# Two of four layer norms from a sum of squares on ScalarE, with centred weights and a new instruction order

## The edit

The weights W of the third layer with its bias, and W2 with its bias of the fourth, are centred over the output features (`centre_tail`, once, on VectorE). Each term added to a normed x then has mean zero over the features, so the last two norms (n = 2 and 3) use the mean of the squares as variance and subtract no mean. ScalarE computes it (`squared`), GpSimd adds the epsilon and takes the power, and the scaling is one factor. `centre` goes. The orders of all engines and the bank table are laid out anew, and the warm-up matmuls are 24 instead of 28.

```diff
-WARM_UPS = (12, 10, 2, 2, 1, 1,)
+WARM_UPS = (12, 2, 5, 1, 3, 1,)
...
 sync:
-        load_qk_weights:0 load_turned:0 load_qk_weights:0.1 load_attention_weights:0 load_turned:1 load_group:0
-        load_gru_weights:0 load_adj:0 load_group:2 load_group:1 load_turned:2 load_adj:1 load_tail_weights:0
+        load_turned:0 load_qk_weights:0.1 load_qk_weights:0 load_attention_weights:0 load_turned:1 load_tail_weights:0
+        load_group:0 load_turned:2 load_adj:0 load_gru_weights:0 load_adj:1 load_group:1 load_group:3 load_adj:2
...
 vector, opening:
+        make_ones:0.1 maxes:0.4 maxes:0.5 maxes:0.6 maxes:0.7 centre_tail:0 lower_queries:0.1 weigh:0.0 maxes:1.0
...
 vector, end:
-        statistics:3.1 add_gru:3.1 shifted:2.2 statistics:3.5 norm1_last:3 add_last:1 norm1_last:3.1 statistics:1.3
-        second_hidden:3 second_hidden:3.1 add_second:3 statistics:3.2 add_last:2 add_second:3.1 statistics:2.3
-        norm2_last:3 statistics:3.6 norm2_last:3.1 add_last:3 statistics:3.3 norm_and_finish:3 add_last:3.1
-        statistics:3.7 norm_and_finish:3.1
+        add_last:0 add_gru:3 statistics:3.1 add_gru:3.1 statistics:3.5 norm1_last:3 add_last:1 second_hidden:3
+        add_second:3 norm1_last:3.1 add_last:2 norm2_last:3 second_hidden:3.1 add_second:3.1 add_last:3 norm2_last:3.1
+        norm_and_finish:3 add_last:3.1 norm_and_finish:3.1
...
 inverse_deviation (GpSimd):
+                if n >= 2:
+                    link(pool.tensor_tensor(var_eps[n][t][:, gs], mean_square[n][t][:, gs], ln_eps[:, gs], ALU.add))
                 pool.tensor_tensor(rstd[n][t][:, gs], var_eps[n][t][:, gs], power[:, gs], ALU.pow).then_inc(done, 1)
...
-            def centre(t, _):
-                pool.wait_ge(var_sb[3].sem, var_sb[3].after(t))
-                pool.tensor_tensor(x[t][:], x[t][:], mean_var[3][t][:, :, 0:1].to_broadcast([P, G, P]),
-                                   ALU.subtract).then_inc(centred_sb.sem, 1)
...
+            def squared(t, i):
+
+                k, n = divmod(i, 4)
+                gs, cols = after_gru(t, k)
+                act.wait_ge(t_sb[n].sem, t_sb[n].after(t, k + 1))
+                for g in range(gs.start, gs.stop):
+                    ins = act.activation(squares[t][:, g], x[t][:, g], ACT.Square, scale=P ** -0.5,
+                                         accum_out=mean_square[n][t][:, g:g + 1])
+                ins.then_inc(var_sb[n].sem, 1)
...
             def norm2(t, half):
-                normed(t, 2, half)
+                act.wait_ge(rstd_sb[2].sem, rstd_sb[2].after(t))
+                for g in range(half * G // 2, (half + 1) * G // 2):
+                    act.activation(x[t][:, g], x[t][:, g], ACT.Copy, scale=rstd[2][t][:, g:g + 1]).then_inc(ln_sb[2].sem, 1)
...
+            def centre_tail(t, _):
+
+                dve.wait_ge(tail_loaded, 16)
+                three = w_tail[:, 0:3 * P].rearrange("p (k o) -> p k o", k=3)
+                dve.reduce_sum(tail_means[:, 0:3], three, AX_X)
+                link(dve.reduce_sum(tail_means[:, 3:5], w32, AX_X))
+                link(dve.tensor_scalar(tail_means[:], tail_means[:], 1.0 / P, None, ALU.mult))
+                dve.tensor_tensor(three, three, tail_means[:, 0:3].unsqueeze(2).to_broadcast([P, 3, P]),
+                                  ALU.subtract).then_inc(tail_centred, 1)
+                dve.tensor_tensor(w32, w32, tail_means[:, 3:5].unsqueeze(2).to_broadcast([P, 2, P]),
+                                  ALU.subtract).then_inc(tail_centred, 1)
...
             def norm_last(t, n, k):
...
-                    ins = dve.tensor_scalar(x[t][:, g], x[t][:, g], mean_var[n][t][:, g, 0:1], rstd[n][t][:, g:g + 1],
-                                            ALU.subtract, ALU.mult)
+                    ins = dve.tensor_scalar(x[t][:, g], x[t][:, g], rstd[n][t][:, g:g + 1], None, ALU.mult)
```

More of the change, by code:

```diff
@@ new lines @@
+        weigh_in_place:2.0 weigh_in_place:2.1 weigh_in_place:2.2 weigh_in_place:2.3 state_low:0.0 inverse_deviation:1
+        inverse_deviation:1.4 inverse_deviation:2 inverse_root_degree:1 state_low:1.0 inverse_root_degree:2
+        inverse_deviation:2.4 weigh_in_place:3.0 weigh_in_place:3.1 state_low:0.1 state_low:2.0 weigh_in_place:3.2
+        weigh_in_place:3.3 state_low:1.1 with_own_state:0 scale_rows:0 first_residual:3 state_low:2.1
+        inverse_deviation:3 inverse_deviation:3.4 state_low:3.0 state_low:0.2 with_own_state:1 state_low:1.2
@@ new lines @@
+        without_diagonal:3 with_own_state:2 state_low:3.1 scale_rows:1 state_low:2.2 with_own_state:3 state_low:0.3
+        inverse_root_degree:3 state_low:1.3 state_low:3.2 state_low:2.3 state_low:0.4 state_low:1.4 state_low:3.3
+        scale_rows:2 scale_rows:3 state_low:2.4 inverse_deviation:0.1 state_low:3.4 inverse_deviation:1.1
+        inverse_deviation:0.2 inverse_deviation:2.1 last_residual:0 inverse_deviation:1.2 inverse_deviation:2.2
+        last_residual:1 inverse_deviation:3.1 inverse_deviation:0.3 last_norm:0 last_residual:2 inverse_deviation:3.5
@@ L104 @@
[L104 to L107, removed]
+        queries:0.0 queries:0.1 values:0 exps:0.0 exps:0.1 queries:1.0 keys:1.0 queries:1.1 exps:0.2 exps:0.3
@@ new lines @@
+        raise_adj:0 keys:1.1 queries:2.0 heads_out:0.0 exps:0.4 exps:0.5 exps:0.6 input_weights:0 keys:2.0
+        input_weights:0.1 exps:0.7 input_weights:0.2 queries:2.1 input_weights:0.3 exps:1.0 exps:1.1 exps:1.2 exps:1.3
+        raise_adj:1 values:1 input_weights:0.4 heads_out:0.1 exps:1.4 exps:1.5 exps:1.6 keys:2.1 attended:0 exps:1.7
+        raise_adj:2 values:2 attended:0.1 heads_out:1.0 raise_adj:3 queries:3.0 high_weights:0 keys:3.0 norm0:0
+        first_rows_high:0 heads_out:1.1 keys:3.1 queries:3.1 exps:2.0 exps:2.1 exps:2.2 exps:2.3 norm0:0.1 values:3
@@ new lines @@
+        exps:2.4 exps:2.5 exps:2.6 exps:2.7 first_state:0 heads_out:2.0 attended:1 first_rows_high:0.1 first_state:0.1
+        state_high:0 attended:1.1 heads_out:2.1 sums_high:0 hidden_half:0 reset_gate:0 attended:2 norm0:1
+        first_rows_high:1 attended:2.1 norm0:1.1 first_state:1 first_rows_high:1.1 first_state:1.1 update_gate:0
+        state_high:1 sums_high:1 norm0:2 first_rows_high:2 candidate:0 exps:3.0 exps:3.1 exps:3.2 exps:3.3
+        hidden_half:1 reset_gate:1 update_gate:1 state_high:0.1 norm0:2.1 first_state:2 first_rows_high:2.1
@@ new lines @@
+        first_state:2.1 heads_out:3.0 state_high:2 candidate:1 exps:3.4 exps:3.5 sums_high:2 state_high:1.1 exps:3.6
+        exps:3.7 hidden_half:2 sums_high:0.1 reset_gate:2 update_gate:2 candidate:2 heads_out:3.1 state_high:2.1
+        sums_high:1.1 attended:3 attended:3.1 hidden_half:1.1 hidden_half:0.1 reset_gate:0.1 update_gate:0.1
+        reset_gate:1.1 norm0:3 first_rows_high:3 sums_high:2.1 norm0:3.1 candidate:0.1 first_state:3 first_state:3.1
+        first_rows_high:3.1 state_high:3 update_gate:1.1 state_high:0.2 candidate:1.1 sums_high:3 hidden_half:2.1
@@ new lines @@
+        hidden_half:3 reset_gate:2.1 reset_gate:3 state_high:1.2 update_gate:2.1 update_gate:3 sums_high:0.2
+        candidate:3 hidden_half:0.2 candidate:2.1 state_high:3.1 reset_gate:0.2 update_gate:0.2 sums_high:1.2
+        state_high:2.2 hidden_half:1.2 candidate:0.2 reset_gate:1.2 sums_high:3.1 update_gate:1.2 state_high:0.3
+        candidate:1.2 hidden_half:3.1 sums_high:2.2 reset_gate:3.1 state_high:1.3 update_gate:3.1 candidate:3.1
+        hidden_half:2.2 reset_gate:2.2 update_gate:2.2 sums_high:0.3 state_high:3.2 candidate:2.2 hidden_half:0.3
@@ new lines @@
+        sums_high:1.3 reset_gate:0.3 hidden_half:1.3 state_high:2.3 update_gate:0.3 candidate:0.3 sums_high:3.2
+        reset_gate:1.3 state_high:0.4 hidden_half:3.2 update_gate:1.3 candidate:1.3 sums_high:2.3 reset_gate:3.2
+        hidden_half:2.3 update_gate:3.2 state_high:1.4 candidate:3.2 sums_high:0.4 reset_gate:2.3 update_gate:2.3
+        state_high:3.3 hidden_half:0.4 reset_gate:0.4 candidate:2.3 update_gate:0.4 sums_high:1.4 candidate:0.4
+        hidden_half:1.4 state_high:2.4 sums_high:3.3 hidden_half:3.3 reset_gate:1.4 reset_gate:3.3 update_gate:3.3
@@ new lines @@
+        update_gate:1.4 norm1:0 norm1:0.1 sums_high:2.4 candidate:1.4 candidate:3.3 hidden_half:2.4 reset_gate:2.4
+        second_turned:0 state_high:3.4 update_gate:2.4 candidate:2.4 norm1:1 norm1:1.1 sums_high:3.4 squared:0.2
+        second_turned:1 hidden_half:3.4 reset_gate:3.4 norm2:0 norm2:0.1 update_gate:3.4 norm1:2 norm1:2.1
+        sums_turned:0 second_turned:2 squared:1.2 candidate:3.4 dense_relu:0 dense_relu:0.1 norm2:1 norm2:1.1
+        squared:2.2 sums_turned:1 squared:0.3 norm2:2 norm2:2.1 dense_relu:1 dense_relu:1.1 sums_turned:2
@@ L117 @@
-        maxes:2.7 add_attention:0 sums_inverse:1.0 statistics:0 add_attention:0.1 normalise:1.0 statistics:0.4
-        sums_inverse:1.1 greatest_weight:0 weigh:2.0 lower_queries:2.1 weigh:2.1 normalise:1.1 weight_scales:0
```

(109 more changed lines are left out.)

176 lines of the change are left out of this document (31 added, 145 removed).

## What the kernel has to compute

```python
x = _layernorm(x + attention(x, adj), axis=-1)
x = _layernorm(x + gated_graph_network(x, adj), axis=-1)   # five recurrent steps
x = _layernorm(x + L2(x, adj), axis=-1)      # dad @ (x @ W.T + b)
x = _layernorm(x + L3(x, adj), axis=-1)      # relu(((1 + eps) * x + adj @ x) @ W1 + b1) @ W2 + b2

def _layernorm(x, axis=-1, eps=1e-05):
    m = jnp.mean(x, axis=axis, keepdims=True)
    v = jnp.var(x, axis=axis, keepdims=True)
    return (x - m) / jnp.sqrt(v + eps)
```

## Where the time went without the edit

| | before |
|---|---|
| time, median of 3 runs | 224.82 us (222.94 to 225.12) |
| profiled execution: time, span | 224.14 us, 222.3 us |
| TensorE matmul busy | 198.0 us (89%) |
| VectorE busy | 184.1 us (83%) |
| ScalarE busy | 148.8 us (67%) |
| GpSimd busy | 99.3 us (45%) |

### Profiler output for the unedited kernel

How to read it: one execution, slowest core, us unless ns; L and a number is a source line. 1 busy time by engine, 2 the same in 40 slices (tenths; PEclk the granted TensorE clock), 3 DMA queues, 4 the chain that set the end, 5 groups by cost and what they waited for, 6 DMA issues and landing times.

```text
span 222.3 us, 4995 instructions; the slowest of 8 cores (219.3 to 222.3 us)
## 1 busy us (share of the span) xinstructions
PE 198.0 (89%) x1733; PEld 120.9 (54%) x1733; DVE 184.1 (83%) x473; ACT 148.8 (67%) x274; POOL 99.3 (45%) x107
## 2 busy tenths in 40 slices
PE   7989997999979899899979999989978897879870
PEld 2475755877654755545434454445445565577350
DVE  6295997997999979969897789979997789895753
ACT  2237887266959788999887797888773769452220
POOL 6024899735434997334222304330213125567641
PEclk9999999999999999999999999999995999999998
DMA  5699801000000020201253422422200200101011
GB/s 74 97 290 233 297 24 47 6 3 3 0 1 3 3 47 0 50 15 33 47 52 61 81 50 47 94 55 42 47 1 2 48 0 0 47 6 47 0 48 46
DMA packets 20807, 11.40 MB, mean 51 GB/s; under 512 B 17328, under 2 KB 17968, under 8 KB 20784
## 3 DMA queue, kind: packets, MB, share of 16 engines
q1 hardware_dynamic: 20784, 11.09, 22.1%
HBM read 5.85 MB, written 1.05 MB: 31 GB/s over the span
## 4 chain that ended last, share of the span: by engine, by line
PE 48%; DVE 21%; ACT 16%; issue 8%; DMA 5%; POOL 1%; POOLq 0%; DVEq 0%; SPq 0%; ACTq 0%
PE bank L1296 14%; PE bank L1177 7%; PE bank L1232 6%; PE bank L1216 5%; PE bank L1172 3%; ACT x L757 3%; PE bank L1391 3%; DVE bank L1078 3%; DMA hn<-h 2%; PE bank L1383 2%; DVE bank L1064 2%; DVE hn L1056 2%; DMA xT<-in_x_T 2%; DVE kept L1070 2%; PE bank L1341 2%
## 5 line engine op out<-in xcount | busy, mean ns | idle before, releaser
L665 POOL TENSOR_TENSOR h<-hT,h 128x512 f16<-128x512 f32 x20 | 23.1, 1159 | 52.9 <-ACT h L792 52.9
L1296 PE MATMUL bank<-h,w_hh 128*128 128x512 f16 x180 | 44.5, 379 | 1.0 <-DVE hT L1084 0.6
L1296 PE MATMUL bank<-agg,w_in 128*128 128x512 f16 x180 | 44.6, 387 | 0.0
L608 POOL TENSOR_TENSOR rstd<-var_eps,power 128x2 f32<-128x2 f32 (+1 forms) x23 | 18.9, 825 | 37.4 <-DVE var_eps L1006 37.4
L1296 PEld LDWEIGHTS bank<-agg,w_in 128*128 128x128 f16 x180 | 17.4, 100 | 21.8 <-issue 3.4
L1296 PEld LDWEIGHTS bank<-h,w_hh 128*128 128x128 f16 x180 | 16.1, 98 | 18.3 <-DVE hn L1056 1.3
L950 DVE TENSOR_REDUCE maxima<-bank 128x4 f32<-128x512 f32 x32 | 20.0, 684 | 4.5 <-PE bank L1232 3.2
L660 POOL TENSOR_TENSOR e<-e,adj_eps 128x512 f32<-128x512 f32 x16 | 20.2, 1278 | 6.9 <-ACT e L740 4.3
L757 ACT ACTIVATE x<-x,shift,rstd 128x128 f32<-128x128 f32 x40 | 17.0, 487 | 6.0 <-DVE shift L1013 5.9
L1056 DVE SCALAR_TENSOR_TENSOR hn<-t_r,bank 128x512 f32<-128x512 f32 x20 | 13.7, 683 | 7.2 <-ACT t_r L810 7.2
L810 ACT ACTIVATE t_r<-bank,b_half,half_unscale 128x512 f32<-128x512 f32 x20 | 15.6, 778 | 4.8 <-PE bank L1296 4.7
(11 more groups left out here) (120 smaller groups left out, 403.5 us busy)
## 6 DMA issues: line engine op xcount, KB each, us to landing
xT<-in_x_T SPq DMA_DIRECT2D x4, 256.0 KB, 6.4
x<-in_x SPq DMA_DIRECT2D x4, 256.0 KB, 9.5
adjT<-in_adj_T SPq DMA_DIRECT2D x4, 256.0 KB, 11.2
adj<-in_adj SPq DMA_DIRECT2D x4, 256.0 KB, 6.8
out<-x SPq DMA_DIRECT2D x3, 256.0 KB, 2.5
w_tail<-in_tail SPq DMA_DIRECT2D x1, 457.5 KB, 12.4
w_gru<-in_gru SPq DMA_DIRECT2D x1, 387.0 KB, 7.7
w_l<-in_L_weight_T SPq DMA_DIRECT2D x1, 320.0 KB, 6.9
```

Source lines behind the costliest of these rows:

```text
L608: pool.tensor_tensor(rstd[n][t][:, gs], var_eps[n][t][:, gs], power[:, gs], ALU.pow).then_inc(done, 1)
L665: pool.tensor_tensor(h16[t % LANES][:, 1, cols], hT[t][:, cols], h16[t % LANES][:, 0, cols], ALU.subtract).then_inc(hlo_sb[t], 1)
L1296: ins = pe.matmul(dst[:, 0:CW], w(a)[:, cols], state(b), start=(start and n == 0), stop=(stop and n == 2))
```

## Forecast, written ahead of the run

VectorE was taken to set the pace at the end, with TensorE's idle time limiting the gain: 224.8 - 3.6 - 2.0 + 1.4 + 0.6 = 221.2 us, range 217.0 to 226.0 us.

## On the chip

New time over old: 0.9607, so faster.

| | before | after |
|---|---|---|
| time, median of 4 runs each | 223.88 us | 215.38 us |
| ratio to before, 95% interval | | 0.9607 (0.9562 to 0.9653) |
| profiled execution: time, span | 224.14 us, 222.3 us | 215.81 us, 213.3 us |

The kernel is 3.9% faster. This is the page of core 4 of the kernel after, which with core 0 is the slowest; its busy line and slices answer to those shown of before. The other views of the kernel after are of core 0, and those of the kernel before of core 4, its slowest.

What follows compares the result with a forecast made beforehand.

Steps and rivals of the forecast that it cites:

- a risk in the opening: Strongest slower case: opening's new order delays recurrent steps by 3 us, squares hold up ScalarE's copies, half the credit arrives: 226.5 us.
- VectorE sets the pace at the end, and TensorE's idle time from 180 to 200 us, 3.6 us, is what can come back: End, 180 to 200 us: of 10.6 us of statistics taken off VectorE, only TensorE's 3.6 us idle time is credited.
- What counts is VectorE's time: End of kernel: taking two norms' statistics off VectorE, 14.1 us in all, 10.6 us for the first three groups, brings gain.
- The factor of the last group's second-to-last norm waits 2.0 us for VectorE: Last group: factor ready at 205.42 us, applied at 207.44 us behind other groups' statistics; 2.0 us credited.
- GpSimd's added constant costs 0.70 us twice, 1.4 us: Last group's two norms: GpSimd adds the constant before the power, in sequence, 0.70 us each; 1.4 us charged.
- The squares take about 32 x 0.48 = 15.4 us of ScalarE: ScalarE gets 32 squares, about 15.4 us; busy 7.13 and 4.87 us from 180 to 200 us, it has little room.
- Centring costs 2 us in the opening, of which 0.6 us count: Busy opening: centring the weights takes some 2 us of VectorE; 0.6 us charged.
- The feared way to a slower kernel: Opening: VectorE waits for the tail weights before its first weighing, delaying the recurrent steps by 3 us; part of 226.5 us case.
- The other feared way: ScalarE's squares hold up its copies for TensorE, so only half of the credit arrives; part of the 226.5 us case.

## Looking back

### Why the prediction missed

The forecast was 221.2 us from 224.8 us, range 217.0 to 226.0 us, with faster by over 1% at 0.55; measured were 215.38 us against 223.88 us. The direction was right, and the forecast gain of 3.6 us was less than half of the 8.5 us measured.

**The main cause, which the prediction had no term for: the new order and the new arithmetic gained only together, as placed in these runs.** The new order with the old norms took 225.6 us (1.0073), the new norms in the old order 231.9 us (1.0344), or 227.6 us (1.0162) with the centring of the weights at VectorE's idle place; both took 215.4 us (0.9607). The new order gives the lead: with the old norms too the last recurrent state ends at 183.0 us instead of 191.5 us (core 4 of each), with the new ones at 181.1 us (core 0). The new arithmetic keeps it: from the end of the last state to the end of the kernel these cores take 30.8 us before, 39.6 us in the new order with the old norms, and 32.2 us with the new ones. With the old norms TensorE is busy 23.4 of the 30 us from 170 to 200 us, with the new ones 26.9 us. The prediction took the order as a risk in the opening and as no gain at all.

**"VectorE sets the pace at the end, and TensorE's idle time from 180 to 200 us, 3.6 us, is what can come back": the failing step.** It read a bound from a stretch of the old order. The relief itself was sized well: 16 of the 24 graph norms of the first three groups stood in that stretch, 7.0 us at 0.44 us each, and VectorE's busy time there fell by 6.9 us. But the new order also moved work out of the end: from 150 us on TensorE was busy 57.8 of 72.3 us before and 51.8 of 63.3 us after. In the new order the old arithmetic costs 10.2 us (225.6 against 215.4 us). In the old order taking it away gave nothing with the placements tried. So the credit of 3.6 us fits neither order. That the direction came out right was partly luck: it was drawn from the arithmetic alone, and with the arithmetic alone, as placed, the kernel was slower.

**"What counts is VectorE's time": only a part.** Refilling VectorE in the new kernel with statistics of a constant tile that nobody waits for cost 1.3 points, about 2.8 us (ratio 0.9734 against 0.9607, with an uncertainty of about 1 point). Letting the norms wait for such statistics in place of ScalarE's squares and GpSimd's addition, with nothing else of the old arithmetic, cost 2.1 points (219.9 us). Putting back the mean's steps alone, a shift on VectorE, a pass of 1.04 us over each of three groups on GpSimd and a scaling with bias, with VectorE's load as in the new kernel, cost 2.0 points (219.54 us). So some two fifths of the 4.7 points that the arithmetic is worth in the new order lie in the steps that centred weights make needless, not in the statistics. The prediction listed the dropped centring pass nowhere in its sum. The Trainium skill, page Perfetto Trace Analysis, section Optimizing Scalar/DVE Operations, says that moving work to ScalarE may make sense where VectorE is saturated; the runs here agree in the new order (219.9 us with the statistics on VectorE, 215.4 us with the squares on ScalarE) and not in the old one (227.6 against 223.9 us), where the squares as placed held up scalings that TensorE waited for.

**"The factor of the last group's second-to-last norm waits 2.0 us for VectorE": the wait is right, the credit somewhat large.** Before it was ready at 205.42 us and used at 207.44 us; after, it is ready at 195.51 us (194.81 + 0.70) and used at 195.99 us, a wait of 0.48 us. So 1.5 us of the 2.0 us went, and no run shows how much of this reached the end. Of the 2.0 us before, 0.6 us were a residual of the same group and not statistics.

**"GpSimd's added constant costs 0.70 us twice, 1.4 us": too large.** The price was taken from the power on the same tile. The addition took 0.20 us, and from the last sum to the last scaling there are 1.89 us after and 1.88 us before: the charge is nil at the last norm, where the squares take no longer than the statistics did.

**"The squares take about 32 x 0.48 = 15.4 us of ScalarE": too large.** They took 9.5 us, 0.298 us for a graph, with the read of the accumulated sum mostly beside the next square; the price had come from the scaling with bias, another form. ScalarE's total rose by 8.4 us.

**"Centring costs 2 us in the opening, of which 0.6 us count": the size is right, and its place decides how much counts.** The kernel after does it in 2.0 us at a time when VectorE was idle before. Timeline of VectorE after:

```profile
17.86 0.54 DVE L903 TENSOR_REDUCE tail_means<-w_tail 128x3 f32<-128x384 f32 x1
...
19.44 0.42 DVE L908 TENSOR_TENSOR w_tail<-w_tail,tail_means 128x256 f32<-128x256 f32 x1
```

The kernel before had VectorE idle at that time:

```profile
16.93 0.69 DVE L956 TENSOR_TENSOR qT<-qT,bank 128x512 f32<-128x512 f32 x1 [0.17 <-PE bank L1172]
19.98 2.49 DVE L950 TENSOR_REDUCE maxima<-bank 128x4 f32<-128x512 f32 x4 [2.37 <-PE bank L1232]
```

In the old order the same work at 32.8 us instead of in this gap, with the tail weights loaded later to match, cost 1.8 points, about 4 us (ratio 1.0344 against 1.0162). How much it costs in the gap wasn't measured alone. The feared way to a slower kernel, VectorE waiting for the tail weights, didn't occur: no idle time stands before 17.86 us. The other feared way, squares that hold up ScalarE's work for TensorE, was seen in the old order, where one wait of TensorE grew from 0.57 to 1.22 us.

**Open.** Within the new order the queues, the bank table, the loads and the warm-up matmuls (24 instead of 28) were only tried together, so which of its moves gives the lead isn't shown. The places of squares and statistics in the two crossed kernels were chosen by hand from traces; a searched order might serve either arithmetic better than measured here. In the old order one group's squares stood ahead of scalings that TensorE waited for, and in the kernel after they stand behind them; no run moved them alone, so it isn't shown that the old order can't use the new arithmetic. Some small VectorE instructions take longer while GpSimd runs a pass: adding the epsilon took 0.83 us at 191.71 us, beside a centring pass that ended within 0.1 us of it, and 0.17 us at 190.18 us. How much of the cost of GpSimd's passes goes this way wasn't measured. TensorE's clock takes part, and its share wasn't measured alone: with the old norms in the new order TensorE is granted 0.69 from 200 us to the end on core 4, in the new kernel 0.64 over a shorter end on core 0.

### What to carry to other kernels

Where the fixed queues of several engines share the end of a kernel, price an arithmetic change together with the order that it allows: crossed runs of old and new arithmetic with old and new order say more than either trace. An idle share bounds a gain only for the order in which it was read. List every step that the change makes needless, also those on engines with time to spare, since a pass of 1 us on GpSimd can push back a factor behind it in the queue.

### What was not expected of the hardware

ScalarE's square with an accumulated sum over 128 x 128 elements takes 0.298 us a graph in a run of them, shorter than its scaling with bias of the same tile (0.483 us); the separate accumulator read of 0.188 us is mostly hidden. On GpSimd an addition over 128 x 2 elements took 0.20 us and the power over the same tile 0.70 us, over 128 x 4 elements 0.20 and 1.01 us.

A wait can be followed by slower matmuls, but need not be. In the old order with the new arithmetic and the early centring, TensorE waited 1.22 and 0.84 us near 188 us on cores 1 and 3. The granted clock was then 0.66 and 0.67 from 190 to 195 us, and eight matmuls took 1.91 us. On core 2, after waits of 1.21 and 0.84 us, the clock was 1.00 and the same matmuls took 1.06 us. By the Trainium skill, page TensorE: Matmul & The Clock Gate, section Part 1: The HAM clock gate (the "warmup" mystery), the gate passes either all or half of the pulses of 2.4 GHz; the two durations, a factor of 1.8 apart, fit a fall from the upper to the lower of these two levels.
